# Attention scores in four row groups of 32 rows, and the next transposes in the free half of a PSUM bank

### Which function is being tuned?

```python
q = split_heads(layernorm(x) @ wq + bq)        # 16 heads of 16
k = split_heads(ctx @ wk + bk)                 # 77 keys
v = split_heads(ctx @ wv + bv)
logits = einsum('bhqd,bhkd->bhqk', q, k) / 4 + mask
x = x + softmax(logits) @ v @ wo + bo
...
x = x + ffn(layernorm(x))   # layer 0: 8 experts, the best 2; layer 1: quantised MLP
```

### What was edited?

The key heads are spread over four row groups of 32 rows with two heads each, instead of two of 64 rows with four heads. A tile then takes eight score matmuls of 154 columns instead of four of 308, each row group writing a bank of its own, both halves g side by side in a bank. The scores signal once per tile, after all eight, and wait for both masks of the tile before. The transposes of x of tile t+3 go to the half of the `pT` bank that the third piece leaves free, and are issued between the queries and the third piece. The mask of the heads takes one more small GpSimd addition; the spread keys are half as long.

```diff
+ROWS_OF_HEADS = P // QH
+HQ = HG // ROWS_OF_HEADS
...
-            of = kt[:, g, :].rearrange("p (b a k) -> p b a k", a=1, k=SK).broadcast_to([P, B, HG // 2, SK])
+            of = kt[:, g, :].rearrange("p (b a k) -> p b a k", a=1, k=SK).broadcast_to([P, B, HQ, SK])
...
+        spare_half = lambda t: pT[:, (J * (t - 3) + J - 1) % 2, D:2 * D]
...
             def turn_x(t, u):
                 pe.wait_ge(normed, t + 1)
                 count(pe, xt_sb, t)
-                count(pe, q_sb, t)
+                count(pe, pt_sb, J * (t - 3) + J - 2)
                 for k in range(G):
-                    mm = pe.transpose(pA[:, k * P:(k + 1) * P], xn[u][:, k * P:(k + 1) * P], sb["ident"][:])
+                    mm = pe.transpose(spare_half(t)[:, k * P:(k + 1) * P], xn[u][:, k * P:(k + 1) * P], sb["ident"][:])
...
             def scores(t, u):
                 pe.wait_ge(q_sb, t + 1)
+                count(pe, masked, G * t)
                 for g in range(G):
-                    count(pe, masked, G * (t - 1) + g + 1)
-                    for half in range(2):
-                        own = slice(half * (P // 2), (half + 1) * (P // 2))
-                        mm = pe.matmul(pS[:, 2 * g + half, 0:HS], q[u][own, g * P:(g + 1) * P],
-                                       K[own, t // TB, g, :], start=True, stop=True)
-                    mm.then_inc(scored, 1)
+                    for r in range(ROWS_OF_HEADS):
+                        own = slice(r * QH, (r + 1) * QH)
+                        mm = pe.matmul(pS[:, r, g * QS:(g + 1) * QS], q[u][own, g * P:(g + 1) * P],
+                                       K[own, t // TB, g, :], start=True, stop=True, skip_group_check=True)
+                mm.then_inc(scored, 1)
...
                 if j == 1:
                     pe.wait_ge(exped, G * t + 2)
+                    pe.wait_ge(xt_sb, min(t + 3, T))
...
                 if has(2):
                     queries(t + 2, u)
+                if has(3):
+                    turn_x(t + 3, 1 - u)
                 if has(0):
                     turn_p(t, u, 2)
...
-                if has(3):
-                    turn_x(t + 3, 1 - u)
                 if has(2):
                     scores(t + 2, u)
...
-                act.activation(xt[u], pA[:, 0:D], ACT.Copy).then_inc(xt_sb, 1)
+                act.activation(xt[u], spare_half(t), ACT.Copy).then_inc(xt_sb, 1)
...
-                dve.wait_ge(scored, G * t + g + 1)
+                dve.wait_ge(scored, t + 1)
...
-                dve.tensor_tensor(sm[u][:, g, :].rearrange("p (b h k) -> p b h k", b=2, k=SK),
-                                  pS[:, 2 * g:2 * g + 2, 0:HS].rearrange("p b (h k) -> p b h k", k=SK),
-                                  every.broadcast_to([P, 2, HG // 2, SK]),
+                dve.tensor_tensor(sm[u][:, g, :].rearrange("p (b h k) -> p b h k", b=ROWS_OF_HEADS, k=SK),
+                                  pS[:, :, g * QS:(g + 1) * QS].rearrange("p b (h k) -> p b h k", k=SK),
+                                  every.broadcast_to([P, ROWS_OF_HEADS, HQ, SK]),
```

More of the change, by code:

```diff
@@ L269, in keys_of @@
             spread = sb["K"][:, :, g, :].rearrange("p b (h k) -> p b h k", k=SK)
-            of = kt[:, g, :].rearrange("p (b a k) -> p b a k", a=1, k=SK).broadcast_to([P, B, HG // 2, SK])
-            own = sb["hmask"][:].rearrange("p (b h a) -> p b h a", b=1, a=1).broadcast_to([P, B, HG // 2, SK])
+            of = kt[:, g, :].rearrange("p (b a k) -> p b a k", a=1, k=SK).broadcast_to([P, B, HQ, SK])
+            own = sb["hmask"][:].rearrange("p (b h a) -> p b h a", b=1, a=1).broadcast_to([P, B, HQ, SK])
             eng.wait_ge(s_kc, g + 1)
@@ L294, in _ @@
             pool.wait_ge(s_c, 9)
-            pool.tensor_tensor(sb["hmask"][:], sb["hm8"][:, 0:HG // 2], sb["hm8"][:, HG // 2:HG],
+            pool.tensor_tensor(sb["hm8"][:, 0:HG // 2], sb["hm8"][:, 0:HG // 2], sb["hm8"][:, HG // 2:HG],
+                               ALU.add).then_inc(s_c, 1)
+            pool.wait_ge(s_c, 10)
+            pool.tensor_tensor(sb["hmask"][:], sb["hm8"][:, 0:HQ], sb["hm8"][:, HQ:HG // 2],
                                ALU.add).then_inc(s_masks, 1)
@@ L312, in _ @@
             pool.iota(sb["spill_i"][:], pattern=[[GW, 2], [1, ST]], base=1 + TOPK * TOKENS, channel_multiplier=ST)
-            pool.wait_ge(s_c, 10)
+            pool.wait_ge(s_c, 11)
             pool.affine_select(out=sb["tri"][:], in_=sb["tri"][:], compare_op=ALU.is_ge, fill=0.0,
@@ L442, in attention_phase @@
         NS = HG * SK
-        HS = NS // 2
+        QS = HQ * SK
         chunks = [(g, c) for g in range(G) for c in range(CK)]
@@ L871, in q_out @@
                 dve.wait_ge(q_ps, t + 1)
-                count(dve, scored, G * (t - 1))
+                count(dve, scored, t - 1)
                 dve.tensor_tensor(q[u][:].rearrange("p (g n) -> p g n", g=G),
@@ L1659, in keys_of @@
                 spread = sb["K1"][:, :, g, :].rearrange("p b (h k) -> p b h k", k=SK)
-                of = kt[g].rearrange("p (b a k) -> p b a k", a=1, k=SK).broadcast_to([P, B, HG // 2, SK])
-                own = sb["hmask"][:].rearrange("p (b h a) -> p b h a", b=1, a=1).broadcast_to([P, B, HG // 2, SK])
+                of = kt[g].rearrange("p (b a k) -> p b a k", a=1, k=SK).broadcast_to([P, B, HQ, SK])
+                own = sb["hmask"][:].rearrange("p (b h a) -> p b h a", b=1, a=1).broadcast_to([P, B, HQ, SK])
                 dve.tensor_tensor(spread, of, own, ALU.mult)
@@ L1985, in build @@
         keep("hm8", [P, HG])
-        keep("hmask", [P, HG // 2])
+        keep("hmask", [P, HQ])
         keep("kmask", [P, CK, HG])
@@ L2016, in attention @@
                 if layer == 0:
-                    sb["K"], sb["V"] = own("K0", [P, B, G, HG * SK // 2]), own("V0", [P, B, G, CK, P // 2])
+                    sb["K"], sb["V"] = own("K0", [P, B, G, HQ * SK]), own("V0", [P, B, G, CK, P // 2])
                     sb["mask"] = own("mask0", [P, TB, SK])
@@ L2024, in attention @@
                 attention_phase(nc, dram, sb, layer)
-        keep("K1", [P, B, G, HG * SK // 2])
+        keep("K1", [P, B, G, HQ * SK])
         keep("V1", [P, B, G, CK, P // 2])
```

### What did one profiled run look like?

The page is one execution under the profiler, slowest core; times in us unless marked ns, Lnnn a source line. Parts: engine busy times, 40 slices in busy tenths (PEclk is TensorE's granted clock), DMA queues, the critical chain, the costliest instruction groups (busy, mean ns, idle before and its releaser), DMA issues. The chain is left out here.

```text
span 1013.1 us, 22590 instructions
## 1 busy us (share of the span) xinstructions
PE 868.3 (86%) x8508; PEld 672.2 (66%) x8508; DVE 755.5 (75%) x1668; ACT 610.0 (60%) x1124; POOL 562.3 (56%) x690
## 2 busy tenths in 40 slices
PE   5799999999688885988887588999999979999995
PEld 4577777777467764777776556777777754555553
DVE  4688887777376675666665469887889857999995
ACT  2466677665344441655554145766776758999994
POOL 3344766644035545256666396769988974334430
PEclk9799999999799999899999879999999989999997
DMA  7481799300012112455553474500000000000000
GB/s 243 66 313 74 300 376 359 145 2 2 1 51 83 72 68 103 139 164 160 177 165 117 130 253 75 86 2 2 2 2 2 3 1 12 27 27 27 27 27 27
DMA packets 49595, 98.99 MB, mean 98 GB/s; under 512 B 10064, under 2 KB 32208, under 8 KB 49488
## 3 DMA queue, kind: packets, MB, share of 16 engines
q1 hardware_dynamic: 36224, 71.79, 20.9%
q0 software_dynamic: 11648, 25.18, 8.4%
q10 hardware_dynamic: 1616, 0.58, 0.2%
HBM read 36.71 MB, written 60.82 MB: 96 GB/s over the span
## 5 line engine op out<-in xcount | busy, mean ns | idle before, releaser
L551 POOL TENSOR_TENSOR sm_a<-sm_a,mx_a 128x616 f32<-128x616 f32 x128 | 158.2, 1236 | 128.2 <-DVE mx_a L867 128.0
L1134 POOL DMA_INDIRECT mixed<-rep,qidx_f x92 | 90.5, 984 | 76.5 <-DVE rep L1634 43.1
L791 ACT ACTIVATE pr_a<-sm_a 128x616 f32<-128x616 f32 x128 | 91.4, 714 | 59.8 <-POOL sm_a L551 59.8
L860 DVE TENSOR_TENSOR sm_a<-pS_a,mask 128x616 f32<-128x616 f32 x128 | 101.0, 791 | 34.4 <-PE pS_a L702 34.4
L1128 POOL DMA_INDIRECT slots<-sx,idx_f x64 | 65.4, 1021 | 81.1 <-DVE idx_f L1527 64.1
L716 PE MATMUL pT_a<-ident,pr_a 128*128 128x128 f32 x640 | 97.0, 282 | 5.0 <-ACT rep L800 2.7
L867 DVE TENSOR_REDUCE mx_a<-sm_a 128x8 f32<-128x616 f32 x128 | 99.0, 774 | 0.0
L739 PE MATMUL pO_a<-aw,ot_a 128*128 128x256 f32 x256 | 73.3, 409 | 24.5 <-DVE ot_a L888 24.2
L702 PE MATMUL pS_a<-K,q_a 64*128 64x308 f32 x512 | 87.2, 460 | 0.0
L716 PEld LDWEIGHTS pT_a<-ident,pr_a 128*128 128x128 f32 x640 | 70.4, 142 | 23.5 <-issue 13.5
L739 PEld LDWEIGHTS pO_a<-aw,ot_a 128*128 128x128 f32 x256 | 43.7, 190 | 43.3 <-DVE ot_a L888 39.9
(11 more groups left out here) (306 smaller groups left out, 2478.8 us busy)
## 6 DMA issues: line engine op xcount, KB each, us to landing
slots<-sx SPq DMA_DIRECT2D x16, 2176.0 KB, 8.5
sx<-slots SPq DMA_DIRECT2D x23, 544.0 KB
x<-x_in SPq DMA_DIRECT2D x4, 1024.0 KB, 11.0
x<-mixed POOLq DMA_DIRECT2D x4, 1024.0 KB, 10.3
out_x<-x SPq DMA_DIRECT2D x32, 128.0 KB, 1.7
rep<-gu_in SPq DMA_DIRECT2D x10, 256.0 KB, 3.7
aw<-aw_in SPq DMA_DIRECT2D x2, 1024.0 KB, 7.1
ha<-mixed SPq DMA_DIRECT2D x2, 1024.0 KB, 7.1
```

What stands on the lines that cost most here:

```text
L551: pool.tensor_tensor(heads, heads, mx[u][:, g, :].rearrange("p (h a) -> p h a", a=1).broadcast_to([P, HG, SK]), ALU.subtract).then_inc(shi ...
L791: act.activation(pr[u][:, g, 0:NS], sm[u][:, g, :], ACT.Exp).then_inc(exped, 1)
L860: dve.tensor_tensor(sm[u][:, g, :].rearrange("p (b h k) -> p b h k", b=2, k=SK), pS[:, 2 * g:2 * g + 2, 0:HS].rearrange("p b (h k) -> p b ...
L1134: pool.indirect_dma_start(dram["mixed"][:], bass.IndirectOffsetOnAxis(qidx[:, at:at + 1], 0), ys[q % 2][:, j, :], None).then_inc(out_moved ...
```

### How fast was the old version?

| what | value |
|---|---|
| median of 3 runs | 1008.33 us (1007.63 to 1012.35) |
| profiled execution | 1014.85 us, its span 1013.1 us |
| mean granted TensorE clock | 0.952 of full speed |
| busy share of the span | PE 86%, VectorE 75%, ScalarE 60%, GpSimd 56% |
| 150 to 200 us (attention, layer 0) | PE 49.62 of 50 us, VectorE 39.08, ScalarE 35.33, GpSimd 34.74, clock 1.00 |
| 700 to 750 us (attention, layer 1) | PE 46.32 of 50 us, VectorE 40.61, ScalarE 33.64, GpSimd 45.86, clock 1.00 |
| scores (L702), whole kernel | 512 instructions, 87.2 us in which one was busy |

### What was expected?

The prediction took attention as bound by a loop of full TensorE with ScalarE and VectorE. 32 x 0.6 + 32 x 0.25 = 27 us, shorter keys at most one more; it stated 983 us, between 968 and 1001.

### What happened to the run time?

New time over old: 0.9831, so faster.

The kernel takes 993.71 us (median of 10 runs, 986.29 to 997.82) against 1010.55 us (median of 10, 1007.63 to 1014.33): a ratio of 0.9831, interval 0.9803 to 0.9859, or 17 us less. Its profiled execution took 992.88 us with a span of 990.8 us, 22.3 us less than the span before.

A forecast was written before the change was run, and what follows sets the result against it.

The forecast's parts named there:

- the shorter keys: Shorter key spread, outside the per-tile sum: worth at most another 1 us.
- Scores in four groups cost 0.75 us a tile: Attention scores on TensorE: sixteen overlapping instructions take 0.6 us plus a tail of 0.15, 0.5 us less per tile.
- The rival: Score weight loads pass one after the other: scores take 1.6 us, tile loses 0.3, about 1028 us; chance of slower 0.08.
- The transposes of x leave the loop: Between project and scores: 0.31 us of transposes move into TensorE's 0.33 us wait for the normalised tile.
- VectorE's side gains less: Mask starts after all scores: VectorE gains 0.31 less about 0.15, plus 0.43 for reciprocals, about 0.6 us per layer 0 tile.
- the wait for reciprocals: VectorE's wait in layer 0, 0.43 us a tile, counted as gained back within the 0.6 us.
- I count 0.25: Layer 1 attention: each of 32 tiles gains 0.25 us, as VectorE is busier and other work interrupts it.
- Other work interrupts: Layer 1: VectorE is busier and interrupted by other work, so 0.25 us a tile is counted instead of 0.6.

### Why the time fell, and why by less than forecast

**The main cause of the measured gain** is that the loop that paces a tile in layer 0 became shorter: from 6.88 us to 6.45 in the first half and 6.16 in the second, 16.2 us over the layer in the profiled executions, of the 22 us between their spans; the medians of the whole kernel lie 17 us apart. The loop runs through TensorE (weigh, project, scores), ScalarE (logarithm, reciprocal) and VectorE (refine, normalise, mask). Both parts of the change shorten it: with four row groups alone the layer took 200.87 us, with the moved transposes alone 205.61, with both 195.03, from 211.25.

**The forecast** was 983 us, between 968 and 1001, with 27 us of gain: 19 in layer 0, 8 in layer 1, at most 1 from the shorter keys. Taken from the 1008.33 us before, 27 us give 981, two less than the number stated. The time, 993.71, lies in the range; the gain was summed 10 us too high. Against 19, 8 and 1 us the traces give 16.2, 0.95 and 1.7.

**Scores in four groups cost 0.75 us a tile instead of 1.23: right.** They hold TensorE for 0.73 us. The rival, weight loads passing one after the other so that the tile gets longer, did not happen: sixteen loads of 128 columns took 0.58 us in all, or 0.036 each. The Trainium skill, TensorE: Matmul & The Clock Gate, section LDWEIGHTS (loading the stationary operand), gives the time of a load in ns as its columns divided by 1.2, whatever its rows; by that, an estimate is 107 ns for 128 columns and 1.7 us for sixteen one after the other. The Trainium skill, TensorEngine Tiling (Array Packing), section Key Properties, says that different tiles can execute loads and matmuls in parallel. The trace agrees with the second: these loads have a mean of 197 ns in the profile, and sixteen of them in 0.58 us overlap.

**The transposes of x leave the loop, as they move into TensorE's wait for the normalised tile: right in kind, 0.22 us instead of 0.31.** With the transposes alone moved, tiles came every 6.66 us instead of 6.88 although TensorE did the same work.

**VectorE's side gains less, since the mask starts after all scores: right for the wait, but 0.6 us a tile was an average of two cases.** The forecast was that VectorE's wait for scores, 0.52 us a tile, shrinks by the transposes' 0.31 less 0.15; it fell to 0.34 (7.2 us in 21 tiles). With four groups alone it was 0.57 in the first half of layer 0, though the scores were 0.5 us shorter, and with the transposes alone 0.31. The forecast also took back the wait for reciprocals, 0.43 us as the mean of 21 tiles (9.0 us). In the trace before these 9.0 us lie in 13 tiles of the second half, 0.69 each (149 to 240 us), and none is listed in the first half (60 to 148 us). So with the whole change the tile gained 0.43 us in the first half and 0.72 in the second; with four groups alone it gained 0.21 and 0.50. In the first half VectorE also takes statistics of a later tile. This tile of layer 1 after, in the timeline of DVE, has the same work and the same 6.45 us, and a tile of the first half of layer 0 (mask at 102.31 us) shows the same two waits:

```profile
705.00 0.80 DVE L867 TENSOR_TENSOR sm_a<-pS_a,mask 128x616 f32<-128x616 f32 x1 [0.34 <-PE pS_a L708]
705.72 0.42 DVE L904 BATCH_NORM_STATS2 st_a<-x 128x6 f32<-128x256 f32 x1
706.05 0.78 DVE L867 TENSOR_TENSOR sm_a<-pS_a,mask 128x616 f32<-128x616 f32 x1
...
707.52 0.42 DVE L928 BATCH_NORM_STATS2 early_a<-x 128x6 f32<-128x256 f32 x1
...
708.07 0.41 DVE L888 TENSOR_TENSOR pO_a<-pO_a,rc_a 128x256 f32<-128x256 f32 x1
...
710.69 0.42 DVE L900 TENSOR_TENSOR x<-pO_a,x 128x256 f32<-128x256 f32 x1 [0.19 <-PE pO_a L746]
711.46 0.80 DVE L867 TENSOR_TENSOR sm_a<-pS_a,mask 128x616 f32<-128x616 f32 x1 [0.34 <-PE pS_a L708]
```

From mask to mask VectorE waits for 0.19 and 0.34 us only, while projection and scores end; nearly all else is its own work. Over layer 0 the gain was 0.52 us a tile on average (16.2 us over 31 steps), against 0.6.

**The failed step is layer 1: "I count 0.25" us a tile, 8 us in all; the layer gave 0.95.** In the 25 steps from its 5th to its 30th tile the change gained 3.0 us, 0.12 a tile; four groups alone gained 2.4 there and the transposes alone 2.7, so something else had closed the loop. "Other work interrupts" was true, but the forecast named VectorE as the busy engine, while in these steps GpSimd takes about half of what the change could give; its 45.86 busy us of 50 in this layer before the change were not used. Its operations for the coming MLP run ahead of the subtraction of the maxima and so delay exponential, logarithm, reciprocal and VectorE. With three of them cut to 8 columns in both kernels, the same steps gained 6.3 us from the same change, 0.25 a tile; with GpSimd's full work it was 3.0. The rest of layer 1's loss stands at its ends: its first four steps took 1.1 us more after the change and the last two 1.0 us more. In those last steps the granted TensorE clock was lower, as two stretches of five us that cover the same place show (after, then before; busy us of the five engines, clock, DMA share, GB/s):

```profile
797.00:802.00 5.00, 3.31 (x22) 2.12 (x26) 2.31 (x6) 2.89 (x6) 4.80 (x7) 0.65 0.00 0
```

```profile
820.00:825.00 5.00, 2.93 (x28) 1.95 (x30) 2.32 (x6) 3.82 (x8) 4.84 (x8) 0.92 0.00 0
```

The mean clock there is 0.65 of full speed against 0.92; in the five us ahead TensorE had been busy 4.09 us after and 3.95 us before, at full clock in both. The lower clock comes in the kernel before too, only later: from about 824 to 827 us it was 0.5, that is 1.2 GHz of 2.4. With either part of the change alone it stayed at full speed to the last added tile, and the last two steps took 12.80 and 12.62 us, where they took 14.46 before and 15.44 after. So part of what layer 1 seemed to lose is this clock; whether the whole change brings it on or one execution differs from the next was not tried.

**A term that was too small is the start.** The forecast gave the shorter keys at most another us; they gave 1.7. The pipeline started 2.4 us earlier (26.45 us instead of 28.87), but VectorE took up the second half of the projected keys 0.7 us earlier (15.07 instead of 15.80), before it spread them. The timelines of DVE and of POOL before:

```profile
17.61 3.62 DVE L363 TENSOR_SCALAR mask<-mask 128x616 f32<-128x616 f32 x1
```

```profile
16.50 3.31 POOL L273 TENSOR_TENSOR K<-kt_a,hmask 128x1232 f32<-128x1232 f32 x1 [12.57 <-DVE kt_a L343]
```

and after:

```profile
16.23 2.58 DVE L368 TENSOR_SCALAR mask<-mask 128x616 f32<-128x616 f32 x1
```

```profile
15.76 1.63 POOL L275 TENSOR_TENSOR K<-kt_a,hmask 128x616 f32<-128x616 f32 x1 [11.54 <-DVE kt_a L348]
```

Halving the keys took 0.6 us off VectorE's own spreading (1.43 to 0.79) and 1.7 us off GpSimd's, and VectorE's next operation, unchanged in size, fell from 3.62 to 2.58 us. The four other traces have these lengths too, within 0.01 us, the short ones where the keys are short; where the first tile was added varied more, from 50.0 to 52.0 us with short keys and from 52.3 to 53.9 with long ones.

### What carries over to other kernels?

When a pipeline's tiles come at one fixed distance, follow the loop through all engines and sort each saved microsecond by whether it lies on the loop: here 0.5 us less of matmul was worth 0.21 where VectorE had a later tile's statistics to take and 0.50 where it had not, and moving 0.3 us of transposes into a wait was worth 0.22 without removing any work. Where the same code runs twice beside different side work, size each place by its own busy engines: here GpSimd was busy 46 of 50 us in layer 1, and the change returned 3.0 us over 25 tiles there and 6.3 with some of that work cut.

### What did the runs show of the hardware that was not expected?

An operation of VectorE can be stretched by GpSimd through its whole instruction. The mask operation above ends 1.42 us after GpSimd's spreading ends in both kernels: before, GpSimd ends at 16.50 + 3.31 = 19.81 and VectorE at 17.61 + 3.62 = 21.23; after, at 17.39 and 18.81. In the four other traces the distance is 1.42 us as well. That fits an operation that is held until GpSimd is done; why 1.42 us are left then stays open, as VectorE's scaling of a mask of the same shape took 0.90 us or less in layer 1 (L908). The Trainium skill, SBUF — State Buffer, section Who interferes with whom, says that VectorE in a two-port mode and GpSimd exclude each other for a whole instruction. The trace agrees in the fixed 1.42 us behind GpSimd's end in both kernels; in which mode VectorE ran, no run shows.

That row groups of TensorE overlap was hoped for; the runs give it a size. Sixteen score instructions of 32 rows and 154 columns end within 0.81 us, though they have a mean of 333 ns, and the same number of columns in two groups of 64 rows took 1.31 us.
